# Pacing the gathers of a recommendation tower by VectorE's progress, with full-height first products and 32-column first-layer steps

**Profile.** The page is one execution under the profiler, slowest core; times in us unless marked ns, Lnnn a source line. Parts: engine busy times, 40 slices in busy tenths (PEclk is TensorE's granted clock), DMA queues, the critical chain, the costliest instruction groups (busy, mean ns, idle before and its releaser), DMA issues.

```text
span 197.0 us, 3278 instructions
## 1 busy us (share of the span) xinstructions
PE 184.5 (94%) x1320; PEld 64.4 (33%) x1320; DVE 144.1 (73%) x137; ACT 42.7 (22%) x64; POOL 135.4 (69%) x202
## 2 busy tenths in 40 slices
PE   6999988969999999999999999799989976999895
PEld 3534533332222222322322222223322212222782
DVE  4889998965899989976663999589664349747600
ACT  4956941030001100111112100110121111210722
POOL 7988899888888888888888888888922200440000
PEclk9999999999999999999999999999999999999999
DMA  6999940000000100000000000000000000000000
GB/s 166 278 290 419 387 138 15 10 17 12 10 13 10 20 10 12 12 14 13 10 13 14 11 13 10 15 13 15 12 0 3 0 0 0 0 5 0 0 0 0
DMA packets 6688, 9.75 MB, mean 49 GB/s; under 512 B 1977, under 2 KB 4477, under 8 KB 6673
## 3 DMA queue, kind: packets, MB, share of 16 engines
q1 hardware_dynamic: 3696, 8.00, 12.6%
q0 software_dynamic: 2944, 1.51, 4.4%
q10 hardware_dynamic: 32, 0.03, 0.1%
HBM read 9.53 MB, written 0.00 MB: 48 GB/s over the span
## 4 chain that ended last, share of the span: by engine, by line
POOL 55%; PE 32%; issue 7%; DVE 2%; DMA 1%; ACT 1%; DVEq 0%; POOLq 0%
POOL gathered L395 41%; POOL pause L402 13%; PE ps L609 10%; PE ps L623 10%; PE ps L634 6%; PE ps L654 4%; PE ps L646 2%; DVE prod L518 2%; DMA gathered<-tbl,ids_sb 1%; POOL sel L384 1%; PE ps L587 1%; PE ps L663 0%; ACT eT L448 0%; POOL sel L387 0%; ACT z_sb L455 0%
## 5 line engine op out<-in xcount | busy, mean ns | idle before, releaser
L518 DVE TENSOR_TENSOR prod<-ps,eT 128x1024 f32<-128x1024 f32 (+2 forms) x91 | 110.2, 1265 | 36.2 <-PE ps L609 31.6
L395 POOL DMA_INDIRECT gathered<-tbl,ids_sb x92 | 92.3, 1003 | 15.2 <-issue 15.0
L609 PE MATMUL ps<-eT,w_sb 32*128 32x512 f32 (+2 forms) x380 | 70.7, 640 | 4.4 <-DVE prod L518 2.9
L623 PE MATMUL ps<-prod,sel 128*32 128x512 f32 x380 | 51.5, 604 | 0.0
L609 PEld LDWEIGHTS ps<-eT,w_sb 32*128 32x128 f32 (+2 forms) x380 | 22.0, 183 | 52.0 <-issue 25.1
L402 POOL MEMSET pause<- 128x256 f32 x91 | 30.3, 333 | 0.1
L503 DVE TENSOR_SCALAR hot<-ids_half,row_of 125x2048 bf16<-125x2048 f16 x34 | 27.8, 881 | 1.5 <-PE ps L576 0.9
L409 POOL TENSOR_TENSOR tabs<-tabs 128x512 f32<-128x512 f32 x8 | 10.1, 1264 | 25.0 <-ACT tabs L469 25.0
L576 PE MATMUL ps<-hot,lower 125*32 125x512 bf16 x272 | 22.0, 401 | 0.0
L634 PE MATMUL ps<-z_sb,w_sb 128*128 128x512 f32 x40 | 20.4, 624 | 0.7 <-ACT eT L448 0.7
L623 PEld LDWEIGHTS ps<-prod,sel 128*32 128x32 f32 x380 | 8.1, 108 | 33.7 <-issue 21.0
(11 more groups left out here) (36 smaller groups left out, 63.5 us busy)
## 6 DMA issues: line engine op xcount, KB each, us to landing
w_sb<-w SPq DMA_DIRECT2D x1, 1536.0 KB
gathered<-tbl,ids_sb POOLq DMA_INDIRECT x92, 2.3
tabs<-hot SPq DMA_DIRECT2D x3, 448.0 KB
w_sb<-wst SPq DMA_DIRECT2D x1, 640.0 KB, 13.1
w_sb<-wst SPq DMA_DIRECT2D x1, 576.0 KB, 12.0
tabs<-hot SPq DMA_DIRECT2D x1, 560.0 KB
w_sb<-wst SPq DMA_DIRECT2D x1, 512.0 KB, 10.5
w_sb<-w SPq DMA_DIRECT2D x1, 512.0 KB
```

Of the source, the lines that this page charges most:

```text
L395: pool.indirect_dma_start(gathered[J][:, b, K * r:K * r + K], None, tables[f], bass.IndirectOffsetOnAxis(ap=ids_sb[:, F * b + f:F * b + f ...
L518: dve.tensor_tensor(prod[:, x:x + n, :], ps[:, s:s + n, :], eT[:, I:I + 1, :].broadcast_to([P, n, B]), ALU.mult).then_inc(multiplied, 1)
L609: mm = pe.matmul(ps[:, RUN_BANK[p] + i - first, :], w_sb[rows, w_tile(q), :], eT[rows, J, :], start=True, stop=True)
L623: mm = pe.matmul(z_ps[K * (u % G):K * (u % G) + K, :], sel[:, u // G, :], prod[:, RUN_SLOT[p] + t - FIRST_TILE[p], :], start=(u < G), stop ...
```

**Starting point.**

| what | value |
|---|---|
| median of 3 runs | 198.73 us |
| the profiled execution's own time, and its span | 198.71 us, 197.0 us |
| PE busy | 184.5 us (94%) |
| DVE busy | 144.1 us (73%) |
| POOL busy | 135.4 us (69%), of it gathers (L395) 92.3 us, clears (L402) 30.3 us |
| ACT busy | 42.7 us (22%) |
| products L609 / sums L623 / first-layer steps L634 on PE | 70.7 / 51.5 / 20.4 us |
| one-hot products L576 + L571 on PE | 22.0 + 14.1 us |
| comparisons L503 / products with block I L518 on DVE | 27.8 / 110.2 us |
| PE busy in 40 to 50 us, in 160 to 170 us | 8.48 us, 8.05 us |

**Task.**

```python
e = jnp.stack([tbl_0[ids[:, 0]], ..., tbl_38[ids[:, 38]]], axis=1)   # (512, 39, 32)
p, q = e[:, ROW, :], e[:, COL, :]                                      # 741 pairs of fields
z = jnp.einsum('bpc,apc,bpa->bp', p, w, q)                             # w: (32, 741, 32)
h = jnp.concatenate([z, dense_ctx], axis=1)                            # 741 + 16
h = jnp.maximum(h @ W_top1 + b_top1, 0.0)                              # 757 -> 512
h = jnp.maximum(h @ W_top2 + b_top2, 0.0)                              # 512 -> 256
y = h @ W_top3
```

**Change tried.** The clears between gathers go; from the fourth on, each gather waits for a count of comparisons (`hot_made`) or of products (`multiplied`), from a table that spreads the gathers evenly over this work. `ids16` and `spread` are widened from 16 to 128 partitions (padded with zeros), and the warm-up products use 128 rows in bfloat16 and are 5 and 6 in place of 2 and 2. The plan does all of a lookup's slices in one step, takes quad 4 earlier, and puts sums ahead of the first-layer step of the same quad. The byte conversion of the first table is split in two. Banks and slots of runs go round in one order for both run lengths. A first-layer matmul of 128 columns becomes four of 32 columns.

```diff
+_bank, _slot, _last = 2, 0, 0
 for _q in range(NQUAD):
     _n = 2 if FIELDS_IN[QUADS[_q][0]] == G else 3
+    if _last not in (0, _n):
+        _bank, _slot = -(-_bank // _n) * _n % TBANKS, -(-_slot // _n) * _n % XTILES
+    _last = _n
     for _i in range(0, QUADS[_q][2], _n):
-        _k = sum(FIELDS_IN[QUADS[_run[0]][0]] == FIELDS_IN[QUADS[_q][0]] for _run in RUNS)
...
-        RUN_BANK.append(_n * (_k % (TBANKS // _n)))
-        RUN_SLOT.append(_n * (_k % (XTILES // _n)))
+        RUN_BANK.append(_bank)
+        RUN_SLOT.append(_slot)
+        _bank, _slot = (_bank + _n) % TBANKS, (_slot + _n) % XTILES
...
-PAUSE = 256
-WARM = [2, 2]
+FIRST_GATHERS = 3
+WARM = [5, 6]
+LOWER_PIECES = [[(0, 4), (4, 8)], [(0, 8)], [(0, 8)], [(0, 10)]]
...
-    steps += [("ids", 0), ("lower", 0), ("ids", 1), ("hot", 0, 0, 8), ("look", 0, 0, 3), ("lower", 1), ("ids", 2),
-              ("look", 0, 3, 8), ("keep", 0), ("lower", 2), ("ids", 3), ("hot", 1, 0, 8), ("look", 1, 0, 8),
-              ("lower", 3), ("keep", 1), ("hot", 2, 0, 8), ("look", 2, 0, 8), ("keep", 2), ("hot", 3, 0, 4),
-              ("quad", 0), ("look", 3, 0, 2), ("hot", 3, 4, 6), ("quad", 1), ("look", 3, 2, 4), ("hot", 3, 6, 8),
-              ("quad", 2), ("look", 3, 4, 6), ("hot", 3, 8, 10), ("quad", 3), ("look", 3, 6, 10), ("keep", 4),
-              ("keep", 3)]
-    sums(1, True)
-    for q in range(4, NQUAD):
+    steps += [("ids", 0), ("lower", 0), ("ids", 1), ("hot", 0, 0, 8), ("look", 0, 0, 8), ("lower", 1), ("keep", 0),
+              ("ids", 2), ("hot", 1, 0, 8), ("look", 1, 0, 8), ("lower", 2), ("keep", 1), ("ids", 3),
+              ("hot", 2, 0, 8), ("look", 2, 0, 8), ("lower", 3), ("keep", 2), ("hot", 3, 0, 6),
+              ("look", 3, 0, 2), ("quad", 0), ("hot", 3, 6, 8), ("look", 3, 2, 4), ("quad", 1), ("hot", 3, 8, 10),
+              ("look", 3, 4, 6), ("quad", 2), ("look", 3, 6, 8), ("quad", 3), ("look", 3, 8, 10), ("keep", 4),
+              ("quad", 4), ("keep", 3)]
+    sums(2, True)
+    for q in range(5, NQUAD):
...
+        sums(q - SEL_LAG, False)
+        sums(q - SEL_LAG - 1, True)
         if early and since >= PACE and all(there(zb) for zb in ROUNDS[early[0][1]]):
             steps.append(("early", *early.pop(0)))
             since = 0
-        sums(q - SEL_LAG, False)
-        sums(q - SEL_LAG - 1, True)
...
+def paced():
+    at, hots, runs = [], 0, 0
+    for step in PLAN:
+        if step[:2] == ("keep", NBLK - 1):
+            break
+        if step[0] == "hot":
+            for _ in range(step[2], step[3]):
+                hots += 1
+                at.append((hots, runs))
+        elif step[0] == "quad":
+            for _ in range(sum(q == step[1] for q, _, _ in RUNS)):
+                runs += 1
+                at += [(hots, runs - 1)] * (RUN_UNITS - 1) + [(hots, runs)]
+    n = NCHUNK * sum(FIELDS_IN[J] for J in GATHERED) - FIRST_GATHERS
+    return [at[(len(at) - SPARE) * g // n] for g in range(n)]
+
+RUN_UNITS = 2
+SPARE = 16
+PACED = paced()
...
-        ids16 = sb("ids16", [NHOT * G, B], F16)
-        spread = sb("spread", [NHOT * G, NHOT * G, HP], F16)
+        ids16 = sb("ids16", [P, B], F16)
+        spread = sb("spread", [P, NHOT * G, HP], F16)
...
-                    if pauses:
-                        pool.wait_ge(paused, pauses)
-                    if (J, r, b) != (*fields[-1], NCHUNK - 1):
-                        pool.memset(pause[:, :], 0.0).then_inc(paused, 1)
-                        pauses += 1
+                if g >= FIRST_GATHERS:
+                    hots, runs = PACED[g - FIRST_GATHERS]
+                    if runs == 0:
+                        pool.wait_ge(hot_made, hots)
+                    else:
+                        pool.wait_ge(multiplied, runs)
+                pool.indirect_dma_start(
...
-                    for i in range(2):
-                        act.activation(lower[i][h][0:HP, :, :], bytes_of[h][0:HP, :, 1 - i::4], ACT.Copy,
-                                       scale=256.0 if i == 0 else 1.0).then_inc(lower_made, 1)
+                    for a, b in LOWER_PIECES[h]:
+                        for i in range(2):
+                            act.activation(lower[i][h][0:HP, :, K * a:K * b],
+                                           bytes_of[h][0:HP, :, 4 * K * a + 1 - i:4 * K * b:4], ACT.Copy,
+                                           scale=256.0 if i == 0 else 1.0).then_inc(lower_made, 1)
...
-                zeros = prod[0:K, 0, :]
+                zeros = prod[:, 0, 0:B // 2].bitcast(BF16)
                 for _ in range(n):
-                    pe.matmul(ps[:, bank, 0:B // 2], zeros[:, 0:P], zeros[:, 0:B // 2], start=True, stop=True)
+                    pe.matmul(ps[:, bank, :], zeros[:, 0:P], zeros, start=True, stop=True)
...
-                        mm = pe.matmul(side_ps, w1_sb[:, zb, P * m:P * m + P], z_sb[:, zb, :],
-                                       start=(zb == ROUNDS[n][0]), stop=(zb == ROUNDS[n][-1]))
+                        for g in range(G):
+                            rows = slice(K * g, K * g + K)
+                            mm = pe.matmul(side_ps[rows, :], w1_sb[:, zb, P * m + K * g:P * m + K * g + K],
+                                           z_sb[:, zb, :], start=(zb == ROUNDS[n][0]), stop=(zb == ROUNDS[n][-1]))
```

More of the change, by code:

```diff
@@ L202, with lowers_of @@
 assert [T for T in TURNS if T in LOOKED] == LOOKED and [T for T in TURNS if T in GATHERED] == GATHERED
+def paced():
[16 more added lines that the diff above has]
+PACED = paced()
 def turns(J):
     return TURNS.index(J) + 1
+def lowers_of(h, c):
+    return 2 * (sum(len(pieces) for pieces in LOWER_PIECES[:h]) + 1 + [a <= c < b for a, b in LOWER_PIECES[h]].index(True))
 def halves_of(h):
@@ L266, in dlrm_tower @@
         z_sb = sb("z_sb", [P, NZ, B])
-        pause = sb("pause", [P, PAUSE])
         h_early = [tabs[:, M1 * B * i:M1 * B * (i + 1)].rearrange("p (m b) -> p m b", m=M1) for i in range(2)]
@@ L296, in dlrm_tower @@
         rows_made = sem("rows_made")
+        ids16_zeroed = sem("ids16_zeroed")
         ids16_made = sem("ids16_made")
@@ L305, in dlrm_tower @@
         rows_in = {J: sem(f"rows_in{J}") for J in GATHERED}
-        paused = sem("paused")
         turned = sem("turned")
@@ L390, in _ @@
             fields = [(J, r) for J in GATHERED for r in range(FIELDS_IN[J])]
-            pauses = 0
-            for J, r in fields:
+            for g, (J, r, b) in enumerate((J, r, b) for J, r in fields for b in range(NCHUNK)):
                 f = BLOCKS[J][r]
[L394 to L398, removed]
-                    if pauses:
-                        pool.wait_ge(paused, pauses)
-                    if (J, r, b) != (*fields[-1], NCHUNK - 1):
-                        pool.memset(pause[:, :], 0.0).then_inc(paused, 1)
-                        pauses += 1
+                if g >= FIRST_GATHERS:
[5 more added lines that the diff above has]
+                pool.indirect_dma_start(
+                    gathered[J][:, b, K * r:K * r + K], None, tables[f],
+                    bass.IndirectOffsetOnAxis(ap=ids_sb[:, F * b + f:F * b + f + 1], axis=0),
+                ).then_inc(rows_in[J], 16)
             for i, (m, n) in enumerate(EARLY):
@@ L415, in _ @@
             act.wait_ge(hot_ids_in, 16)
-            act.activation(ids16[:, :], hot_ids_sb[:, :], ACT.Copy).then_inc(ids16_made, 1)
+            act.wait_ge(ids16_zeroed, 1)
+            act.activation(ids16[0:NHOT * G, :], hot_ids_sb[:, :], ACT.Copy).then_inc(ids16_made, 1)
             act.wait_ge(rows_numbered, len(ROW_SETS))
@@ L461, in _ @@
                         act.wait_ge(mlp_in, 16 * len(mlp_loads))
-                        act.wait_ge(lower_made, 2 * NHOT)
+                        act.wait_ge(lower_made, lowers_of(NHOT - 1, NSLICE[-1] - 1))
                         act.wait_ge(hot_used, len(hot_block))
@@ L483, in _ @@
         def _(dve):
-            dve.memset(prod[0:K, 0, :], 0.0).then_inc(warm_zeroed, 1)
+            dve.memset(prod[:, 0, 0:B // 2], 0.0).then_inc(warm_zeroed, 1)
+            dve.memset(ids16[:, :], 0.0).then_inc(ids16_zeroed, 1)
             dve.wait_ge(consts_made, 1)
-            dve.tensor_copy(spread[:, :, :], ident[0:NHOT * G, 0:NHOT * G].rearrange("p (f o) -> p f o", o=1)
-                            .broadcast_to([NHOT * G, NHOT * G, HP])).then_inc(spread_made, 1)
+            dve.tensor_copy(spread[:, :, :], ident[:, 0:NHOT * G].rearrange("p (f o) -> p f o", o=1)
+                            .broadcast_to([P, NHOT * G, HP])).then_inc(spread_made, 1)
             n = K * FIELDS_IN[NBLK - 1]
@@ L562, in _ @@
                         pe.wait_ge(tab_in[h], 16 * len(tab_pieces))
-                        pe.wait_ge(lower_made, 2 * (h + 1))
                         if h == 2:
@@ L567, in _ @@
                         n = SLICE_BASE[h] + c
+                        if any(c == a for a, _ in LOWER_PIECES[h]):
+                            pe.wait_ge(lower_made, lowers_of(h, c))
```

(2 more changed lines are left out.)

**Forecast.** TensorE, busy 94% of the span, was taken to set the pace, with VectorE limiting the first lookups. Gains of 3, 1 and 3 us, with first-layer steps at zero, gave 198.7 - 7 = 191.7 us, range 187.5 to 196.8.

**Outcome.** New time over old: 0.928, so faster.

The changed kernel takes 184.72 us (median of 4 runs, 184.55 to 185.15). Beside it the kernel before took 199.55 us (198.34 to 203.52); the ratio is 0.928, 95% interval 0.921 to 0.935. The ratio and its interval leave out the run of 203.52 us, which counts as slow. The profiled execution took 184.85 us with a span of 183.1 us, so the two profiles lie 13.9 us apart.

A forecast was written before the change was run, and what follows sets the result against it.

The forecast's parts named there:

- 32-column first-layer steps: First-layer matmuls on TensorE: four concurrent 32-column pieces take about as long as one 128-column matmul, 1.02 us; gain zero.
- Full-height first products: First lookups: filling all array rows earlier, with the split byte conversion, starts them sooner; VectorE is the limit, so 1 us.
- Shorter comparisons: Lookups on VectorE: without clears, 34 comparisons get shorter; half of 34 x 0.18 us counted, 3 us gained.
- The wait for a gather and the new bank order: Transposes' 2.2 us wait for a gather goes, and part of products' 2.9 us wait for a bank; 3 us together.
- The rival, gathers released late by VectorE's progress: Transposes wait for several late gathers, a few us per block over five blocks, giving 203 us; slower overall had chance 0.07.

**Why the prediction was wrong.**

The forecast was 191.7 us, 7 us gained, in a range from 187.5 to 196.8 us; measured were 184.72 us, a gain of 13.9 us between the profiles. The direction was right; the forecast gain was half of the measured one.

The main cause of the measured time: two paths of nearly equal length were shortened at once. Before, the last gather that the transposes of block 8 (one of the ten blocks of fields) need came through GpSimd's chain of gathers and clears at 125.8 us, and TensorE stood there only 1.3 us earlier. The parts of the change on TensorE bring it there at 117.2 us, and without the clears the gather that it needs starts at 111.5 us instead of 123.2. With the clears put back and all else changed, the kernel took 196.17 us, 11.5 us more: TensorE stood 4.4 us at that gather, until 126.1 us, and then ran at half the granted clock for some 6 us. With the paced waits put alone into the kernel before, it took 0.985 of the time before (0.979 to 0.991). Neither path alone gives the gain: 1.5% for the pacing alone, 3.1% for all the other parts, 7.2% together.

What failed are terms of the sum. Row by row, VectorE's products tell where the gain arose:

| where | forecast us | measured us |
|---|---|---|
| lookups and first products, until the run of seven products | 3 + 1 | 6.3 |
| the wait for a gather, and the turn to the last block, whose products go in runs of three tiles and not two | 3 | 1.4 + 3.1 |
| the 12 first-layer steps | 0 | 2.2 |
| the last block's transposes | not priced | 0.75 |

*32-column first-layer steps, put at zero.* This step failed. The prediction compared busy time per matmul, 1.02 us and about the same for four sums, which leaves out what lies between steps of different shape. With 128-column steps put back the kernel took 187.05 us, 2.3 us more: 0.2 us at each of 12 steps, whose sums and step together took 2.91 us against 2.71 us. The Trainium skill ("TensorEngine Tiling (Array Packing)", Key Properties) says that changing the tiling mode drains the engine; a 32-column step beside the sums has their shape, and the 0.2 us are in line with it. They don't show that the drain is the cause: the smaller weight loads, 110 ns against 188 ns, changed with it.

*Full-height first products (128 rows in place of 16 and 32), put at 1 us because VectorE was taken for the limit of the lookups.* This step failed too. VectorE looked busy without gaps, but it can run only six slices ahead of TensorE, by its six buffers, and TensorE was behind from its slow start. With the narrow products put back the kernel took 187.94 us, 3.2 us more; a slice took 1.28 us until 14.5 us against 0.65 us, and VectorE waited 3.2 us for TensorE. (The lengths that the prediction compared, 0.64 and 0.39 us, understate the slow start; from slice to slice it was 1.28 against 0.65 us.)

*Shorter comparisons, put at 3 us.* The shortening was right and larger, from 881 to 751 ns, 4.6 us over 34 comparisons, but it is worth nothing by itself: with the paced waits alone in the kernel before, comparisons took 761 ns and the later products started no earlier (50.98 against 50.71 us). Only with TensorE's start mended do they count: with the clears put back in the changed kernel, comparisons of 902 ns cost 2.7 us.

*The wait for a gather and the new bank order, put at 3 us together.* The 2.2 us that the prediction counted for the gather were the wait of a weight load; TensorE's own wait was 1.3 us, and 1.4 us were gained. The bank order was worth more: with the old banks the kernel took 189.36 us, 4.6 us more. The waits return for 3.1 us in all. The prediction saw the 2.9 us of them that TensorE shows and counted only a part. The rest is a granted clock of 0.50 after these waits, 1.7 us in the traced execution, which came in two of four executions.

*The order of steps (the last lookup's slices, one quad earlier, sums ahead of first-layer steps) was not priced at all.* With the old order the kernel took 187.77 us, 3.1 us more: 2.0 us around the first products and 0.75 us at the last block's transposes, where a first-layer step waits for ScalarE.

*The rival, gathers released late by VectorE's progress (203 us), did not come.* Gathers follow each other every 1.25 us where they have fallen behind, against 1.44 us with a clear, and no transposes waited for one.

What stays open: whether the clears themselves lengthened the comparisons or the gathers' starting points within them, and whether the paced waits are needed at all, since no run leaves out the clears without adding the waits. The changes of order were taken back only together, and the split of the first table's conversion was not tried alone.

**What to carry to other kernels.**

When the chain of waits names one engine for half the span and another engine is 94% busy, as here, look for two walls: find where each of them stands at the point where they meet, and price a change by the later of the two. An engine without gaps can still be paced by another through a few buffers; look at how far it may run ahead before calling it the limit. Count the time from step to step, not the busy time of one, before putting a change of a matmul's shape at zero; here pieces of the neighbours' shape saved 0.2 us a step.

**What the runs showed of the hardware.**

The first matmuls' pace depends on what TensorE did before. After products on 16 and 32 rows from 1.5 us on, lookups on 125 rows, from 8.9 us on, ran at 0.43 us for four concurrent matmuls until 13.8 to 14.5 us; after products on 128 rows from 1.25 us on, they ran at 0.22 us from the first, at 8.0 us. The granted-clock column reads 1.00 in both, so at the start of this kernel the pace has to be read from the spacing of matmuls. Rows, data type and number of these products were changed together; which of them raised the pace was not told apart.

Waits of 0.91 and 1.95 us with one product and one set of sums between them were followed by a granted clock of 0.50, the 1.2 GHz level, in the traces of two kernels (the changed one with the old banks; the one before with the paced waits alone) and not in the trace of the kernel before. It differs between executions of one kernel: with the old banks the mean granted clock was 0.991 in two of four executions (189.84 and 190.08 us) and 1.000 in two (188.66 and 188.88 us), and the kernel before, run beside the experiments, had 0.983 to 1.000. The changed kernel, in which these waits are gone, had 1.000 in all four.
